# The weighted sums of a head in one PSUM bank, in two stages, and a ring of three banks for the scores

**Profile.** One profiled execution on the slowest core, in us unless ns is written; L12 is line 12 of the kernel. 1 busy time (PEld: TensorE's weight loads), 2 busy tenths in 40 slices (PEclk: granted clock), 3 DMA queues, 4 the chain that ended last, 5 costly groups with the idle time before them and its releaser, 6 DMA issues.

```text
span 1463.3 us, 32157 instructions
## 1 busy us (share of the span) xinstructions
PE 1329.3 (91%) x12106; PEld 788.0 (54%) x12170; DVE 1204.2 (82%) x2378; ACT 928.3 (63%) x2028; POOL 742.8 (51%) x964
## 2 busy tenths in 40 slices
PE   5998589999999999999999999999999999999781
PEld 3887335555555555555555555555555555555341
DVE  6775698788989898989899898989898989888334
ACT  2454137766766767767676767676776766766761
POOL 4453223355555646464646555656555555634541
PEclk8999799999999999999999999999999999999995
DMA  6200661503333333333333324141423333330000
GB/s 237 98 34 9 71 74 20 65 9 45 44 39 50 40 49 40 50 39 50 40 50 38 51 28 57 17 58 19 59 30 45 45 39 50 40 49 3 7 6 5
DMA packets 59633, 65.83 MB, mean 45 GB/s; under 512 B 20312, under 2 KB 58200, under 8 KB 58456
## 3 DMA queue, kind: packets, MB, share of 16 engines
q1 hardware_dynamic: 59048, 62.59, 29.1%
q10 hardware_dynamic: 432, 1.20, 0.2%
HBM read 13.38 MB, written 2.90 MB: 11 GB/s over the span
## 4 chain that ended last, share of the span: by engine, by line
PE 68%; DVE 18%; ACT 6%; issue 5%; POOL 2%; DMA 1%; SPq 0%; ACTq 0%; POOLq 0%; DVEq 0%
PE PS L1230 17%; PE PS L1192 15%; PE PS L1207 13%; DVE NM L862 9%; PE PS L1242 4%; PE PS L1210 4%; ACT PT L671 3%; PE PS L1320 2%; PE PS L1328 2%; PE PS L1373 1%; DVE NP L862 1%; DVE S L885 1%; DVE YC L888 1%; PE PS L1350 1%; DVE OT L876 1%
## 5 line engine op out<-in xcount | busy, mean ns | idle before, releaser
L671 ACT ACTIVATE PT<-PS 128x392 f32<-128x392 f32 (+3 forms) x1408 | 685.1, 523 | 239.9 <-PE PS L1192 231.7
L862 DVE TENSOR_REDUCE NM<-PS 128x1 f32<-128x452 f32 (+4 forms) x1216 | 677.4, 586 | 84.1 <-PE PS L1210 44.6
L1207 PE MATMUL PS<-KA,QA 125*128 125x452 bf16 (+5 forms) x2048 | 487.5, 290 | 38.1 <-DVE NM L862 15.1
L1192 PE MATMUL PS<-QA,KA 128*128 128x392 bf16 (+3 forms) x1344 | 459.8, 345 | 39.1 <-ACT PT L671 38.3
L521 POOL TENSOR_SCALAR_AFFINE_SELECT PT<-PT 128x512 f32<-128x512 f32 (+1 forms) x384 | 255.7, 676 | 251.0 <-ACT PT L671 248.4
L1230 PE MATMUL PS<-PT,VA 128*32 128x196 f32 (+4 forms) x5120 | 306.2, 366 | 0.6 <-POOL PT L521 0.6
L1207 PEld LDWEIGHTS PS<-KA,QA 125*128 125x128 bf16 (+1 forms) x2048 | 186.8, 100 | 151.2 <-DVE NM L862 57.3
L1192 PEld LDWEIGHTS PS<-QA,KA 128*128 128x128 bf16 (+1 forms) x1408 | 142.6, 102 | 217.4 <-ACT PT L671 121.1
L1210 PE MATMUL PS<-MASKB,IDB 128*128 128x128 bf16 (+3 forms) x896 | 225.9, 252 | 0.0
L1230 PEld LDWEIGHTS PS<-PT,VA 128*32 128x32 f32 x5120 | 137.7, 109 | 148.9 <-issue 119.7
L862 DVE TENSOR_REDUCE NP<-PS 128x2 f32<-128x392 f32 (+1 forms) x192 | 112.5, 601 | 30.6 <-PE PS L1210 29.3
(11 more groups left out here) (210 smaller groups left out, 1448.3 us busy)
## 6 DMA issues: line engine op xcount, KB each, us to landing
QA<-Q SPq DMA_DIRECT2D x192, 177.0 KB, 6.4
X<-in_x SPq DMA_DIRECT2D x8, 1176.0 KB, 7.5
KA<-K SPq DMA_DIRECT2D x128, 44.2 KB, 6.8
KA<-K2B SPq DMA_DIRECT2D x64, 44.2 KB, 6.9
MT<-MK SPq DMA_DIRECT2D x64, 44.2 KB, 4.3
out<-OUT SPq DMA_DIRECT2D x16, 160.0 KB
H<-in_txt SPq DMA_DIRECT2D x8, 256.0 KB, 7.5
QA<-NT SPq DMA_DIRECT2D x32, 33.2 KB
```

What stands on the lines that cost most here:

```text
L671: act.activation(PT[j][0:r, e0:e0 + ne, lo - j * P:lo - j * P + w], PS[0:r, ring_bank(S_BANKS, p, slot), 0:ne * w].rearrange("p (e w) -> p ...
L862: dve.tensor_reduce(dst, PS[0:r, ring_bank(M_BANKS, 1 - p, slot), 0:ne * w].rearrange("p (e w) -> p e w", e=ne), AX.X, ALU.max, negate=Tru ...
L1192: pe.matmul(PS[0:r, ring_bank(S_BANKS, p, slot), 0:ne * w], KA[p][:, n, j * P:j * P + r], QA[p][:, h0:h0 + ne, lo:lo + w], start=True, sto ...
L1207: mm = pe.matmul(bank[:, e * w:(e + 1) * w], QA[q][0:P - MROWS, n * EXPERTS + e0 + e, s0:s0 + r], KA[q][0:P - MROWS, n, lo:lo + w], start= ...
```

**Timings so far.**

| | us |
|---|---|
| median of 3 runs | 1468.23 |
| lowest, highest | 1467.84, 1468.33 |
| profiled execution, its own time | 1465.51 |
| profiled execution, span | 1463.3 |
| TensorE busy (matmuls) | 1329.3 (91%) |
| VectorE busy | 1204.2 (82%) |
| ScalarE busy | 928.3 (63%) |
| GpSimd busy | 742.8 (51%) |
| mean granted TensorE clock | 0.973 |

**Task.**

```python
sx = jnp.einsum('bsh,ndh->bnsd', x, hl_w) + hl_b[None, :, None, :]
pad = sx == 0
q = jnp.einsum('bnsd,neod->bneso', sx, wq)
k = jnp.einsum('bnsd,nod->bnso', sx, wk)
v = jnp.einsum('bnsd,nod->bnso', sx, wv)
scores = jnp.einsum('bnesd,bntd->bnest', q, k) * d ** 0.5 + causal
att = jax.nn.softmax(scores, axis=-1)
qkv = jnp.einsum('bnest,bntd->bnesd', att, v)
qkv = jnp.where(pad[:, :, None], 0.0, qkv)
...
gs = jax.nn.softmax(jnp.einsum('bnsf,nef->bnse', out, gate_w) + gate_b[None, :, None, :], axis=-1)
mixed = jnp.einsum('bnsed,bnse->bnsd', out.reshape(b, nh, s, ne, d), gs)
...  # residual, norm, two small layers, norm, gate over the heads
```

**Change tried.** The weighted sums of a head are made in two stages in one bank (6). The pieces for queries 0 to 511 come first, at slots 9, 18 and 23. VectorE multiplies them into OT at slot 23. At slot 25 all pieces for queries 512 to 707 are made in the same bank, after a wait for VectorE's low product; a second product follows at slot 27. ScalarE's wait before it writes a tile of PT again is split in the same way, with a new semaphore `low_summed`. Bank 5 comes free: the scores' ring has banks 0 to 2, the maxima's banks 3 to 5. OT's turn starts at slot 34 and waits for the low product in its first part and for the high one in its second. Some offsets of the other work move by one slot, and the second projection by five (31 to 36).

```diff
--- before.py
+++ after.py
@@ -141,17 +141,18 @@
 assert UNITS == len(UNITS_M) == 22
 SLOTS = HEADS * UNITS
 
-PV_AT = (10, 18, 25, 27)
-PIECES = ((PV_AT[0], 0, 0, BANK),
-          (PV_AT[0], 0, BANK, SEQ),
-          (PV_AT[1], 1, P, BANK),
-          (PV_AT[1], 1, BANK, SEQ),
-          (PV_AT[2], 2, 256, BANK),
-          (PV_AT[2], 2, BANK, SEQ),
-          (PV_AT[2], 3, 3 * P, BANK),
-          (PV_AT[2], 3, BANK, SEQ),
-          (PV_AT[3], 4, BANK, SEQ),
-          (PV_AT[3], 5, 5 * P, SEQ))
+LOW_AT, HIGH_AT = (9, 18, 23), (25, 25)
+LOW_TILES = BANK // P
+PIECES = ((LOW_AT[0], 0, 0, BANK),
+          (LOW_AT[1], 1, P, BANK),
+          (LOW_AT[2], 2, 2 * P, BANK),
+          (LOW_AT[2], 3, 3 * P, BANK),
+          (HIGH_AT[0], 0, BANK, SEQ),
+          (HIGH_AT[0], 1, BANK, SEQ),
+          (HIGH_AT[0], 2, BANK, SEQ),
+          (HIGH_AT[0], 3, BANK, SEQ),
+          (HIGH_AT[1], 4, BANK, SEQ),
+          (HIGH_AT[1], 5, 5 * P, SEQ))
 LAST_UNIT = [max(u for u, x in enumerate(UNITS_S) if x[0] == j) for j in range(TILES)]
 
 Q_PARTS, K_PARTS = (1, 1, 2, 2, 1, 3), (1, 2, 1, 2, 3, 1)
@@ -159,7 +160,7 @@
 KDIM = PARTS * D
 MROWS = 3
 
-MASK_LAG, OT_AT, SEL_AT = 1, 27, 35
+MASK_LAG, OT_AT, SEL_AT = 1, (23, 27), 34
 
 
 
@@ -359,7 +360,7 @@
 
             return ((0, width // 2), (width // 2, width))
 
-        S_BANKS, M_BANKS, PV_BANK, MISC = (0, 1), (2, 3, 4), 5, 7
+        S_BANKS, M_BANKS, PV_BANK, MISC = (0, 1, 2), (3, 4, 5), 6, 7
 
         def ring_bank(banks, p, slot):
 
@@ -380,15 +381,15 @@
         PROJ_HALF = (2, 0, 1)
         OUT_LAG, NORM_LAG = 0, 9
         A_AT = (2, 3, 5, 6, 9, 10)
-        RELU_LAG, REST_LAG, CAST_LAG = 0, 2, 8
-
-        PROJ_AT = (22, 31, 38, 45, 65, 74)
-        V_AT, TURN_AT, RESID_AT = (3, 7), (16, 19), 20
-        DEN_AT, MIX_AT, Y_AT = 17, 31, 35
-        FX_AT, FC1_AT, FC2_AT, Z_AT = 50, 52, 60, 63
-        FO_AT, FG_AT = 77, 82
-        MAX0_AT, MAX1_AT = 67, 9
-        SPLIT0_AT, SPLIT1_AT = 50, 6
+        RELU_LAG, REST_LAG, CAST_LAG = 0, 2, 9
+
+        PROJ_AT = (22, 36, 38, 45, 65, 74)
+        V_AT, TURN_AT, RESID_AT = (3, 6), (16, 19), 20
+        DEN_AT, MIX_AT, Y_AT = 16, 31, 34
+        FX_AT, FC1_AT, FC2_AT, Z_AT = 50, 53, 61, 63
+        FO_AT, FG_AT = 77, 81
+        MAX0_AT, MAX1_AT = 68, 9
+        SPLIT0_AT, SPLIT1_AT = 53, 5
         CLEARS, WIDE_CLEARS, FIRST_CLEARS = 11, 2, 6
 
         def known_first_heads(b):
@@ -666,8 +667,11 @@
                     r = rows(j)
                     act.wait_ge(S("scores"), count + 1)
 
-                    if UNITS_S[u - 1][0] != j or u == 0:
-                        at_least(act, "summed", (it * HEADS + n - 1) * TILES + j + 1)
+                    if u == 0 or UNITS_S[u - 1][0:2] != (j, lo):
+                        if lo < BANK:
+                            at_least(act, "low_summed", (it * HEADS + n - 1) * LOW_TILES + j + 1)
+                        else:
+                            at_least(act, "summed", (it * HEADS + n - 1) * TILES + j + 1)
                     act.activation(PT[j][0:r, e0:e0 + ne, lo - j * P:lo - j * P + w],
                                    PS[0:r, ring_bank(S_BANKS, p, slot), 0:ne * w].rearrange("p (e w) -> p e w", e=ne),
                                    ACT.Exp).then_inc(S("exped"), 1)
@@ -868,13 +872,16 @@
                     dve.wait_ge(S("maxed"), b * SLOTS + (half + 1) * SLOTS // 2)
                     stage(dve.tensor_tensor(NM[:, TILES - 2:TILES, h8], NM[:, TILES - 2:TILES, h8], NP[:, :, h8], ALU.min), "max_whole")
 
-                def sums(b, n, q):
-
-                    dve.wait_ge(S("summed"), (b * HEADS + n + 1) * TILES)
-                    dve.wait_ge(S("pads_in"), 16 * EXPERTS * (b + 1))
-                    at_least(dve, "raw_psum", b * HEADS + n)
-                    stage(dve.tensor_tensor(OT[:, 0:SEQ], PS[:, PV_BANK:PV_BANK + 2, :].rearrange("p a w -> p (a w)")[:, 0:SEQ],
-                                            MT[q][:, n, :], ALU.mult), "ot")
+                def sums(b, n, q, part):
+
+                    if part == 0:
+                        dve.wait_ge(S("low_summed"), (b * HEADS + n + 1) * LOW_TILES)
+                        dve.wait_ge(S("pads_in"), 16 * EXPERTS * (b + 1))
+                        at_least(dve, "raw_psum", b * HEADS + n)
+                        stage(dve.tensor_tensor(OT[:, 0:BANK], PS[:, PV_BANK, :], MT[q][:, n, 0:BANK], ALU.mult), "ot_low")
+                    else:
+                        dve.wait_ge(S("summed"), (b * HEADS + n + 1) * TILES)
+                        stage(dve.tensor_tensor(OT[:, BANK:SEQ], PS[:, PV_BANK, 0:SEQ - BANK], MT[q][:, n, BANK:SEQ], ALU.mult), "ot")
 
                 def inner_norm(name, b, slot, at, src, v, gain, bias, dst):
 
@@ -916,11 +923,13 @@
                             whole_maxima(it + 1, 0)
                     if C and slot == 0:
                         whole_maxima(it, 1)
-                    if D1 and slot == OT_AT + 3 * UNITS - SLOTS:
-                        sums(it - 1, HEADS - 1, 1 - p)
-                    for n in range(HEADS - 1):
-                        if C and slot == OT_AT + n * UNITS:
-                            sums(it, n, p)
+                    for n in range(-1, HEADS):
+                        for part in range(2):
+                            if slot == n * UNITS + OT_AT[part]:
+                                if n >= 0 and C:
+                                    sums(it, n, p, part)
+                                if n < 0 and D1:
+                                    sums(it - 1, HEADS - 1, 1 - p, part)
                     if A:
                         b = it + 2
                         h = H[:, bass.ds(b, 1), :, :].rearrange("p o t e -> p (o t) e")
@@ -1216,28 +1225,29 @@
 
                     _, j, lo, hi = PIECES[piece]
                     r = rows(j)
-                    first_of_tile = piece == 0 or PIECES[piece - 1][1] != j
-                    last_of_tile = piece == len(PIECES) - 1 or PIECES[piece + 1][1] != j
-                    if first_of_tile:
-                        pe.wait_ge(S("masked"), (b * HEADS + n) * TILES + j + 1)
+                    high = lo >= BANK
                     if piece == 0:
                         at_least(pe, "ot", b * HEADS + n)
                         if n == 0:
                             pe.wait_ge(S("va"), 2 * b + 2)
-                    bank, at = divmod(lo, BANK)
-                    of_bank = [x for x, (_, _, lo_x, _) in enumerate(PIECES) if lo_x // BANK == bank]
+                    if piece == LOW_TILES:
+                        pe.wait_ge(S("ot_low"), b * HEADS + n + 1)
+                    if lo == j * P:
+                        pe.wait_ge(S("masked"), (b * HEADS + n) * TILES + j + 1)
+                    if high:
+                        pe.wait_ge(S("exped"), b * SLOTS + n * UNITS + LAST_UNIT[j] + 1)
+                    at = lo % BANK
                     for e in range(EXPERTS):
-                        mm = pe.matmul(PS[32 * e:32 * e + 32, PV_BANK + bank, at:at + hi - lo], VA[q][0:r, j, n, :],
-                                       PT[j][0:r, e, lo - j * P:hi - j * P], start=(piece == of_bank[0]),
-                                       stop=(piece == of_bank[-1]))
-                    if last_of_tile:
-                        mm.then_inc(S("summed"), 1)
+                        mm = pe.matmul(PS[32 * e:32 * e + 32, PV_BANK, at:at + hi - lo], VA[q][0:r, j, n, :],
+                                       PT[j][0:r, e, lo - j * P:hi - j * P], start=(piece in (0, LOW_TILES)),
+                                       stop=(piece in (LOW_TILES - 1, len(PIECES) - 1)))
+                    mm.then_inc(S("summed" if high else "low_summed"), 1)
 
                 def to_tokens(b, n, part):
 
                     if part == 0:
                         side_bank("raw", b * HEADS + n + 1)
-                        pe.wait_ge(S("ot"), b * HEADS + n + 1)
+                    pe.wait_ge(S("ot" if part else "ot_low"), b * HEADS + n + 1)
                     for t in range(part * TILES // 2, (part + 1) * TILES // 2):
                         mm = pe.matmul(side(TILES * SELC)[:, t * SELC:(t + 1) * SELC], OT[:, t * P:(t + 1) * P], SEL[:, n, :],
                                        start=True, stop=True)
```

**Predicted.** TensorE was taken to bound the steady stretch, leaving only its idle time to win. From 1468 us, -23 for exponential waits, +4 for the second product and +7 for low-product and mask waits gave 1456 us, range 1437 to 1480.

**Effect.** The edit cost 0.87% of the run time.

The changed kernel takes 1481.13 us (median of 4 runs, 1477.47 to 1484.3), the kernel before 1468.28 us in the same session. The ratio is 1.0087, with a 95% interval of 1.0063 to 1.0111: slower by about 13 us, and just outside the predicted range. The profiled execution took 1484.3 us (span 1482.3) and is the longest of the four.

What follows compares the result with a forecast made beforehand.

Steps and rivals of the forecast that it cites:

- 10% of slack: VectorE in the steady stretch: busy about 180 of each 200 us, so only a third of its added work shows.
- TensorE bounds the kernel, and its columns stay the same: Steady stretch, 600 to 1000 us: TensorE busy about 192 of each 200 us; the change only reorders each head's columns.
- The third bank removes the waits for exponentials: Scores' ring: ScalarE may lag one more exponential (523 ns), so about two thirds of 35 us go, -23 us.
- the change can win only the idle time of the matmul row, 35 us: TensorE's idle time, 16.4 us in 400, is all there is to win; exponential waits of 12.2 us scale to 35.
- The second product: VectorE's product of sums and mask, split in two: 0.15 to 0.2 us more per head, +4 us showing.
- The early masks and the wait for the low product together: High sums wait for VectorE's low read and need the last tile's mask two slots earlier: 0.1 us per head, +7 us.
- the 0.6 us that TensorE waited for masks: TensorE's mask waits in the kernel before, 0.6 us in all, cited as hardly any waiting.
- the last tile alone: High pieces at the end of a head: they need the last tile's mask two slots earlier, within the +7 us.
- TensorE stays at full clock: TensorE in the steady stretch: the clock should stay full after the change; no time put on it.
- The rival told of: VectorE a full ring behind, TensorE waits in all 64 heads: +38 instead of +7, about 1487 us; chance of slower 0.26.

**Why the prediction was wrong, and what the loss is made of.**

The prediction was 1456 us, a gain of 12; the kernel took 1481.1 us, 13 us more than before. A slot below is one of the 88 steps in which the engines treat one sequence, 22 for each head, of 0.87 us each; one sequence is one iteration.

**The main cause.** With all other work at its old slots, the loss comes from making the weighted sums in two stages, and not from the third bank. In two stages the sums of key tiles 2 to 5 begin two slots earlier than before, those of the first tile one slot earlier. GpSimd has then not yet masked the exponentials that they read. The stages alone, with two banks for the sums, a ring of two for the scores and all other work at its old slots, took 1497.1 us, ratio 1.0203: 30 us more. Of the waits of TensorE's matmuls from 300 to 1200 us, 26.5 us were for masks there, and the kernel before lists none; the waits for exponentials hardly changed (31.6 against 27.8 us). That mask waits are most of the 30 us is read from this trace; the stages with early masks were not run.

**What holds the masks.** GpSimd does its work in the order of the program. The inner norm's power (24 values in each partition to the power -0.5) takes 4.18 us, and the masks of three or four tiles of the second head wait behind it; at slot 31 the four products of the mixture (the experts' outputs times their gates) hold the mask of its first tile. With the power replaced by a product the changed kernel took 1461.5 us, about 19 us less; the kernel before took 1457.3 us, about 10 us less. The difference of some 9 us, of 13 in all, is what the power costs only because of the change. Over 900 us the mask waits fell from 19.7 to 8.4 us by it and the waits for VectorE's maxima from 20.5 to 16.6, so the greater part of it goes through the masks.

**What took the place of the waits for exponentials.** From 300 to 1200 us TensorE's matmuls waited 34.9 us in the kernel before and 53.7 us in the changed one. The 27.8 us for exponentials went. In came 19.7 us for masks, 8.0 us for the low product, 13.6 us more for VectorE's maxima (20.5 against 6.9) and 5.5 us for ScalarE's side work. So VectorE, which the prediction gave 10% of slack, became a limit beside the masks; how much of this is due to the second product was not separated.

**Why moving the stages doesn't help.** With the sums one slot later the mask waits were gone, but the kernel took 1495.0 us, about 12 us more than the changed one by their ratios (1.0166 and 1.0087). TensorE's wait for the low product rose from 8.0 to 26.5 us in 900 us, and ScalarE waited 25.4 us for the high sums before it could overwrite the exponentials' buffers PT. In one bank the order low sums, product, high sums, next exponentials is a chain, held on one side by the masks and on the other by VectorE and the buffers.

**Point by point.**

- TensorE bounds the kernel, and its columns stay the same: right. Its sums were busy for 310.5 us, 306.2 before.
- The third bank removes the waits for exponentials, put at 23 of 35 us: right in kind, and at the old slots of the side work about right in size. Those waits of the matmuls are gone wholly (27.8 us in 900 before, none listed after). With the side work at its old slots, three banks with shared sums against two with sums of their own gave ratios of 1.0065 and 1.0203, a gain of 20 us after the cost of sharing; with the 6 us of sharing put back this is 26 us, an estimate. With the side work moved the third bank was worth more: the changed kernel with the ring cut back to two banks took 1534.8 us, about 56 us more by the ratios (1.0467 and 1.0087). That the change can win only the idle time of the matmul row, 35 us, was unsound as a bound: those two kernels have 4.5 and 4.7 us of matmul waits per iteration and differ by 3.2 us in its length, so the row hides short stalls.
- The second product, put at 10 to 13 us of VectorE of which 4 show: it cost 139 ns for each of 64 heads, 8.9 us, a little less than put. How much of it shows was not measured by itself.
- The early masks and the wait for the low product together, put at 7 us: this is the step that failed. With the 4 us of the second product the prediction gave back 11 us. The stages alone, second product included, cost 30 us, and the sharing of the bank about 6 us more (measured with a ring of two, the side work moved). The prediction took the 0.6 us that TensorE waited for masks in the kernel before as a sign of slack, and named the last tile alone. The trace of the kernel before has the slack itself: in the second head the sums of key tile 3 began 0.55 us after their mask, those of the first tile 0.8 us, in each of 11 iterations. Moved forward by two slots and by one, they waited 1.45 and 0.76 us in each iteration with the stages alone. The weight loads of the sums had waited for masks already, 5.1 us in 900.
- TensorE stays at full clock: not quite. In four stretches of the profiled execution it fell to the lower level (below). That is some 4 to 5 us of the 19 us by which this execution, the longest of four, exceeds the profiled one of the kernel before, an estimate from the length of the iterations.
- The rival told of, 1.2 us of waiting for VectorE's reduction and product less 0.6 us of work in every head, +38 us: its time of about 1487 us is nearer than the forecast, but the mechanism is not what the trace shows. The waits for the low product were 8.0 us in 900 us, about 10 us in all.
- The moved side work was left out of the sum, without a reason. With a ring of three it changes little (ratio 1.0065 without it, 1.0087 with it, intervals that overlap). With a ring of two it costs 81 us over the kernel before, where ScalarE stands 4.6 us in each iteration (50.5 us in 11) behind GpSimd's cast, and 31 us once the stages are made. On equal terms, from two banks with sums of their own to three with shared sums, the ring gains 48 us with the side work moved and 20 us without. So the third bank hides most of what the moved side work costs.

The account with the side work at its old slots is: stages +30 us, the ring of three less the cost of the shared bank -20 us, together +10 us (ratio 1.0065); the moved side work makes it +13 us, a step within the noise. The sizes depend on this order. Taken the other way, at a ring of two, the moved side work costs 81 us, the stages then save 20 us, and the ring of three with the shared bank gains 48. Both ways end at +13 us. What holds for the changed kernel is that its side work at the old slots does not remove the loss, and that its third bank gains. How the 30 us divide between the masks, the second product and the shape of the bursts (the high sums are one burst of 1.99 us) was not separated.

**What to carry to other kernels.**

Before work on the bottleneck engine is moved earlier, look at what its producers do in exactly those slots: a producer in order behind one long operation (4.2 us here against slots of 0.9 us) has its slack used up soon, and a small wait before says nothing of how much slack there was. Read the slack from the trace, as the time from the producer's end to the consumer's start (0.55 us here, for a move of two slots). Freeing a buffer by making two users share another turns two loose waits into a chain; count the cost of the chain, not only the value of the buffer. On TensorE read the waits of the weight loads beside those of the matmuls: two kernels whose iterations differ by 4% had the same matmul waits. And take a change of several parts apart in more than one order, since the same part cost 30 us in one place and saved 20 in another.

**What the runs showed of the hardware that was not expected.**

Short stalls of TensorE may cost more than their length, through the clock. In the iteration of the changed kernel around 940 us TensorE was busy for 1.20 and 0.96 us of two stretches of 2 us, and right after them the granted clock was at half of full speed, the level of 1.2 GHz (columns as in the first view; the last three are clock, DMA share, GB/s):

```profile
940.00:944.00 4.00, 3.68 (x25) 1.61 (x24) 3.91 (x8) 4.00 (x11) 2.60 (x2) 1.00 0.01 2
944.00:946.00 2.00, 1.20 (x12) 0.70 (x12) 1.95 (x4) 0.81 (x3) 2.00 (x1) 1.00 0.00 0
946.00:948.00 2.00, 0.96 (x17) 0.33 (x16) 1.79 (x4) 0.41 (x1) 2.00 (x4) 0.96 0.00 0
948.00:950.00 2.00, 2.00 (x11) 0.81 (x4) 2.00 (x4) 0.00 (x0) 1.83 (x4) 0.50 0.00 0
950.00:952.00 2.00, 2.00 (x23) 1.23 (x25) 1.07 (x3) 1.18 (x3) 1.70 (x3) 0.69 0.00 0
```

That iteration took 79.4 us where most took 78.0. From 300 to 1400 us the trace of the changed kernel has four such stretches of 3.4 us each, that of the kernel before none. With the side work alone moved, where TensorE stalled up to 2.6 us at a time, there were eight, three of them of 6.8 us, and iterations of 81.6 to 83.9 us. Stalls of the same length came in the other iterations of the changed kernel too (0.78 us at 634.9 us), and no fall of the clock followed most of them.

The power on GpSimd was the other surprise. Its two places in the changed kernel (busy, mean ns, idle before):

```profile
L605 POOL TENSOR_TENSOR S<-S,NEG_HALF 128x24 f32<-128x24 f32 x30 | 129.6, 4321 | 2.5
L559 POOL TENSOR_TENSOR S<-S,NEG_HALF 128x6 f32<-128x6 f32 x16 | 21.5, 1345 | 1.3
```

It takes 4.3 us for 24 elements in each partition and 1.3 us for 6, while a mask of up to 512 takes 0.65 us.
